# Other PSUM banks for the shift, the normed transposes and the layer state

**Trace summary.** How to read it: one execution, slowest core, us unless ns; L and a number is a source line. 1 busy time by engine, 2 the same in 40 slices (tenths; PEclk the granted TensorE clock), 3 DMA queues, 4 the chain that set the end, 5 groups by cost and what they waited for, 6 DMA issues and landing times. The chain is left out here.

```text
span 723.7 us, 13717 instructions
## 1 busy us (share of the span) xinstructions
PE 603.2 (83%) x5096; PEld 453.1 (63%) x5096; DVE 461.9 (64%) x928; ACT 375.8 (52%) x686; POOL 392.6 (54%) x268
## 2 busy tenths in 40 slices
PE   3548788998877988768898799998899988997877
PEld 3347678887755856456676557665566665575754
DVE  5745575371888036969887765888657877572333
ACT  3026755368424564636676466665638655545221
POOL 3584046014861039898997735888627877360000
PEclk9959999998989999989999999999999999999969
DMA  9934468575623400111101000110101010011001
GB/s 276 321 110 138 113 175 253 147 217 149 202 80 103 111 16 23 37 37 31 32 16 27 21 16 17 23 23 17 30 1 31 16 32 16 16 24 38 1 0 30
DMA packets 41148, 53.62 MB, mean 74 GB/s; under 512 B 5061, under 2 KB 29434, under 8 KB 41082
## 3 DMA queue, kind: packets, MB, share of 16 engines
q1 hardware_dynamic: 39034, 48.54, 24.5%
q0 software_dynamic: 2048, 4.20, 1.9%
HBM read 36.09 MB, written 9.18 MB: 63 GB/s over the span
## 5 line engine op out<-in xcount | busy, mean ns | idle before, releaser
L1503 PE MATMUL ps<-cst,arena 128*128 128x128 f32 x782 | 120.8, 287 | 57.6 <-POOL arena L838 12.8
L1503 PEld LDWEIGHTS ps<-cst,arena 128*128 128x128 f32 x782 | 91.7, 146 | 90.7 <-issue 46.9
L831 POOL TENSOR_TENSOR rn<-ssq,cst 128x16 f32<-128x16 f32 x32 | 94.9, 2964 | 63.0 <-DVE ssq L1345 62.3
L825 POOL TENSOR_TENSOR arena<-arena,tabs 128x512 f32<-128x512 f32 x64 | 95.2, 1508 | 9.9 <-ACT arena L928 9.9
L838 POOL TENSOR_TENSOR arena<-arena,rn 128x1024 f32<-128x1024 f32 x32 | 68.5, 2141 | 34.7 <-DVE arena L1336 31.9
L1327 DVE TENSOR_TENSOR arena<-arena,tabs 128x1024 f32<-128x1024 f32 x32 | 50.9, 1589 | 44.5 <-ACT arena L928 44.5
L1680 PE MATMUL ps<-wqkv,arena 128*128 128x512 f32 x128 | 66.6, 646 | 2.4 <-ACT arena L916 2.0
L791 POOL TENSOR_TENSOR arena<-arena 128x1152 f32<-128x1152 f32 x16 | 34.7, 2188 | 45.7 <-PE ps L1598 27.8
L998 ACT ACTIVATE arena<-ps,arena 128x128 f32<-128x128 f32 x184 | 52.3, 369 | 13.1 <-PE ps L1648 12.8
L928 ACT ACTIVATE arena<-ps 128x1024 f32<-128x1024 f32 x32 | 32.8, 1024 | 45.2 <-PE ps L1680 45.1
L1656 PE MATMUL ps<-arena 128*128 128x128 f32 x368 | 51.5, 285 | 2.8 <-ACT arena L1004 2.3
(11 more groups left out here) (190 smaller groups left out, 1297.4 us busy)
## 6 DMA issues: line engine op xcount, KB each, us to landing
arena<-in_pack SPq DMA_DIRECT2D x46, 515.0 KB, 3.9
arena<-arena SPq DMA_DIRECT2D x56, 130.0 KB, 2.3
slot_rows<-arena SPq DMA_DIRECT2D x2, 1472.0 KB, 11.5
arena<-slot_rows SPq DMA_DIRECT2D x46, 64.0 KB
out_rows<-arena SPq DMA_DIRECT2D x46, 64.0 KB
wqkv<-in_L_ffn_wqkv SPq DMA_DIRECT2D x1, 1536.0 KB
x<-in_x SPq DMA_DIRECT2D x4, 256.0 KB, 4.7
out<-x SPq DMA_DIRECT2D x4, 256.0 KB, 2.6
```

Source lines behind the costliest of these rows:

```text
L825: last = g.tensor_tensor(o[:, :, :, a:a + HD], q[:, :, :, c:c + HD], bc(tabs[:, l, 1, t, :, a:a + HD], 2, H1), ALU.mult)
L831: g.tensor_tensor(rn[:, b % 2], ssq[:, b % 2], mhalf, ALU.pow).then_inc(rn_ready, 1)
L1503: return nc.tensor.transpose(dst, src, ident)
```

**Timings so far.**

| | before |
|---|---|
| median of 3 runs | 717.49 us (716.91 to 721.6) |
| profiled execution | 725.51 us, span 723.7 us |
| mean granted clock of TensorE | 0.95 |
| busy: TensorE | 603.2 us, 83% |
| busy: VectorE | 461.9 us, 64% |
| busy: ScalarE | 375.8 us, 52% |
| busy: GpSimd | 392.6 us, 54% |

**Reference program.**

```python
xn = _layernorm(x)
x = x + _L0_attn_ref(xn, ...) + _L0_ffn_ref(xn, ...)
xn = _layernorm(x)
x = x + _L1_attn_ref(xn, ...) + _L1_ffn_ref(xn, ...)

def _layer(x, ...):               # _L1_ffn_ref: two layers of this
    h = shift_token(x)            # second half of the features from one token before
    q, k, v = jnp.split(h @ wqkv, 3, axis=-1)
    q, k = rotary_xpos(l2norm(q) * qs, l2norm(k) * ksc)
    o = local_attention(q, k, v)  # 8 heads of 64, windows of 64 and the one before
    x = x + o @ wo
    h = layernorm(shift_token(x)) * lg + lb
    a, g = jnp.split(h @ w1 + b1, 2, axis=-1)
    return x + (a * gelu(g)) @ w2 + b2
```

**Modification.** Four lines of bank numbers change. The shift goes from bank 3 to bank 0 for both sequences of a pair, the normed transposes from banks 6 and 7 to bank 3 for both, and the state transposes of the second layer from banks 3 and 7 to banks 1 and 3. The state transposes of the first layer's second pair go to bank 3 for both sequences (before, 3 and 7). Nothing that is computed changes, nor any engine's order.

```diff
-        SHIFT_BANK, HNT_BANK, OUT_BANK, STATE_BANK = (3, 3), (6, 7), (6, 7), (3, 7)
+        SHIFT_BANK, HNT_BANK, OUT_BANK, STATE_BANK = (0, 0), (3, 3), (6, 7), (1, 3)
         HIDDEN_BANKS = ((0, 1), (6, 7), (4, 5))
 
         def state_bank(b, inst):
 
-            return XT_BANK if inst == 0 and b < U else STATE_BANK[b % U]
+            return STATE_BANK[b % U] if inst else XT_BANK if b < U else STATE_BANK[1]
```

**Outcome.** New time over old: 0.971, so faster.

The kernel took 701.92 us (median of 6 runs, 696.23 to 702.46) against 719.55 us before in the same runs (median of 6, 716.91 to 722.25). The ratio is 0.971, 95% interval 0.966 to 0.975: 2.9% faster (the two medians alone differ by 2.5%). The profiled execution took 701.89 us, its span is 700.1 us. That of before took 725.51 us, 6 us over its median, so the 23.6 us between the two spans are more than the change gained. Ratios, and the medians beside them, leave out a few executions in a slower state: two with the shift moved alone, and two of before that were run beside the last two experiments.

A forecast was written before the change was run, and what follows sets the result against it. TensorE, working in order, was taken to set the pace in the layers. Removing 19.0 us of bank waits, less 2.4 and about 1 us added, nets 15.6 us; four fifths, 13 us, gives 704.5 us, range 698 to 713.

The forecast's parts named there:

- its largest term: Normed transposes' wait on banks 6 and 7 until VectorE has normalised the weighted values: 12.2 us in 7 places, to go.
- the waits of the normed transposes and of one state transpose: TensorE's waits for VectorE's normalising, 12.2 us in 7 places, one of them a state transpose; all to go.
- only norm_h, VectorE's layer norm ahead of the normed transposes, would be left to wait for: Normed transposes in bank 3: the scores' reader finishes ahead of norm_h, so only norm_h is waited for; no cost set.
- the rival in the prediction: VectorE and GpSimd are as full, so idling moves to score maximum, rotation and norm_h: 716 us; within 1% given 0.19.
- The discount to four fifths: Whole saving: VectorE has nearly as much work as TensorE in those steps, so 13 us counted of net 15.6 us.
- the net 15.6 us: TensorE's list: 19.0 us of waits removed, less 2.4 us at the shift and about 1 us at the scores.
- The added wait for ScalarE's copy of the raw projections: Shift waits until ScalarE has moved the raw projections out of bank 0: about 0.4 us, six times, 2.4 us.
- The state transposes: In bank 3 they hold the next scores for a copy, about 1 us by estimate; one wait for normalising goes.
- The forecast let VectorE copy the shift out of bank 0 while TensorE makes the scores: Bank 0 is next used by the output transposes, behind the scores, so the shift's copy has the scores' time to finish.

The follow-up runs named there:

- the last two experiments: Only the first, then only the second sequence's normed transposes of a pair moved to bank 3, against the kernel before: ratios 0.991 (711.49 us) and 0.987 (709.4 us).

**Why the prediction was right.**

The forecast was 704.5 us, 13 us saved, with a range of 698 to 713; the measured 701.92 us is in it, 17.6 us under the median of before in the same runs. The mechanism (waits of TensorE that hang on the banks) was right, and its largest term was sized too small.

**The main cause.** TensorE, which works in order, no longer stands at the normed transposes until VectorE has normalised the weighted values that lie in the same banks. With only these transposes moved to bank 3 the kernel took 0.975 of the time of before (0.970 to 0.980), the whole change 0.971 (0.966 to 0.975); between the starts of tile 10 and of tile 30 (of 32, counted from 0) they alone save 15.85 of the 19.62 us. Those intervals overlap, so the whole-kernel times do not tell the two kernels apart; the start times of the tiles do. There the shift, moved alone, saves 4.0 us apart from what the clock did.

**The step that was off: the waits of the normed transposes and of one state transpose were priced at their idle time, 12.2 us.** They were worth 17.5 us (15.85 with the normed transposes moved alone, and 1.64 with the state transposes moved alone). What was missed is the clock. The normed transposes of a pair's second sequence idled 2.06 us; behind that the granted clock was 0.52, and the four projections that follow took 3.4 to 3.6 us instead of 1.88. With all banks as before and TensorE merely kept at work for part of that wait, by six transposes that nobody reads, each of the three places got 1.69 us shorter, 5.1 us in all, and the kernel took 714.46 us against 719.59. The rows for this stood in the trace before, one step behind the ones that were read.

**That only norm_h, VectorE's layer norm ahead of the normed transposes, would be left to wait for held, but that wait was priced at nothing.** The second sequence's transposes still idle 1.08 us for norm_h, three times. VectorE by then works without a gap, and norm_h itself took 2.44 us there, beside an instruction of GpSimd, instead of 1.11: 1.33 us longer, more than the whole wait. So the rival in the prediction, that the idle time moves to VectorE's norm_h, came true for this much: of 2.06 us of idling 0.98 us was saved there. Besides, a wait of 0.77 us at the output projection in the same step went.

**The discount to four fifths** was put on the net 15.6 us because VectorE has nearly as much work as TensorE. At the shift, removing the scores' waits of 1.05 to 1.23 us and adding one of 0.33 us gave 0.64 and 0.81 us per step, and with the shift moved alone the same: 4.35 us in six steps, of some 4.8 us of idling, with 0.37 us given back at the next wait. There a discount of that size about fits. On the whole sum it does not: that 13 us came near 17.6 us is in part luck, since the clock (5.1 us) and the idling that stayed for norm_h (3.2 us) were both left out and work against each other. The added wait for ScalarE's copy of the raw projections was forecast at 2.4 us and measured 2.0 us.

**The state transposes** were forecast right in what goes (1.4 us) and wrong in what comes: the scores behind lost nothing, where about 1 us had been set against them. Moved alone they gain 1.64 us, once, and lose 0.10 us between tile 10 and tile 30.

**A cost that was not seen.** The forecast let VectorE copy the shift out of bank 0 while TensorE makes the scores. That holds only while there are scores. Behind the last tile there are none, and VectorE is busy with the linear attention. The output transposes, which share bank 0 with the shift, wait for its copy. TensorE's timeline after, and then with only the normed transposes moved, where the shift is in bank 3:

```profile
660.78 0.49 PE L1894 MATMUL ps<-xn,cst 128*128 128x192 f32 x2
662.71 0.63 PE L1503 MATMUL ps<-cst,arena 128*128 128x128 f32 x4 [1.44 <-DVE arena L1468]
664.02 1.67 PE L1768 MATMUL ps<-wo,arena 128*128 128x128 f32 x8 [0.69 <-ACT arena L970]
665.48 2.13 PE L1850 MATMUL ps<-arena 128*128 128x144 f32 x8
```

```profile
664.99 0.49 PE L1894 MATMUL ps<-xn,cst 128*128 128x192 f32 x2
665.32 0.60 PE L1503 MATMUL ps<-cst,arena 128*128 128x128 f32 x4
666.60 1.16 PE L1768 MATMUL ps<-wo,arena 128*128 128x128 f32 x8 [0.69 <-ACT arena L970]
667.60 1.15 PE L1850 MATMUL ps<-arena 128*128 128x144 f32 x8
```

The wait is 1.44 us, and the matmuls behind it ran slowly in that execution (2.13 against 1.15 us); with the shift moved alone the wait was there too (1.43 us), but those matmuls took 1.15 us. How much of the slow stretch belongs to the wait stays open.

**What stays open** is the rest of the stretch behind the last tile. From the start of that tile's values to the end it took 83.5 us before, 81.24 us after and 77.13 us with only the normed transposes moved, at mean granted clocks of 0.91, 0.95 and 0.98. In the six profiled kernels that keep the shift in bank 3 it spread from 77.1 to 83.5 us, so one execution of each does not tell what the change does there. Between the tiles the changed kernel gained 21.2 us (19.62, and 1.63 at the state transposes), its median 17.6 us. Where the other 3.6 us went is not shown, and by the whole kernel's time the shift and the state transposes add nothing that can be told from noise: 701.92 us with them, 701.46 us with the normed transposes moved alone.

**What to carry to other kernels.**

When a bank is shared, ask which reader on which engine empties it, and where that reader stands in its engine's list: a bank whose reader runs ahead of the data that the next writer needs anyway costs no wait. Price a wait on TensorE with the speed of the matmuls behind it, not with its idle time alone. Look at the end of the kernel separately: the work that hides a new wait in the middle may be missing there.

**What the runs showed of the hardware.**

**In these steps the clock fell behind waits of 2 us and more, not behind shorter ones.** Among the pairs between tile 10 and 30, the q and k projections behind the normed transposes ran at 1.88 us after no idling or 0.86 to 1.65 us of it, in every kernel; behind 2.06 to 2.07 us, and 3.33 us with only the first sequence's transposes moved, they took 2.79 to 3.58 us in all places but one (1.88 us, with the shift moved alone). In the places with 2.06 us TensorE had also waited 0.77 us for VectorE shortly before. This is no rule for other places: behind the last tile, with only the normed transposes moved, a wait of 2.08 us left the matmuls at full speed.

**VectorE and GpSimd held each other up.** Norm_h took 1.11 us in the kernel before, with no instruction of GpSimd beside it (timeline before):

```profile
507.00 1.11 DVE L1110 TENSOR_SCALAR arena<-arena,mv,rstd 128x128 f32<-128x128 f32 x4
```

It took 2.44 us at the second sequence in the changed kernel. There GpSimd was rotating at the same time (timeline after):

```profile
494.13 2.50 POOL L825 TENSOR_TENSOR arena<-arena,tabs 128x512 f32<-128x512 f32 x2
...
494.79 2.44 DVE L1110 TENSOR_SCALAR arena<-arena,mv,rstd 128x128 f32<-128x128 f32 x4
```

Where VectorE's rotation took 2.96 us instead of 1.22, it had begun 0.02 us after an instruction of GpSimd, ended 1.1 us after that one's end, and the next one of GpSimd took 2.26 us instead of 1.25 (timeline with only the second normed transposes moved):

```profile
497.92 1.90 POOL L838 TENSOR_TENSOR arena<-arena,rn 128x1024 f32<-128x1024 f32 x1
497.94 2.96 DVE L1327 TENSOR_TENSOR arena<-arena,tabs 128x1024 f32<-128x1024 f32 x1 [0.86 <-ACT arena L928]
...
499.78 2.26 POOL L825 TENSOR_TENSOR arena<-arena,tabs 128x512 f32<-128x512 f32 x1
```

The Trainium skill, "SBUF — State Buffer", section "Who interferes with whom", says that the two engines share a pair of ports as an exclusive lock, that a VectorE instruction with two SBUF inputs contends with a GpSimd instruction that reads SBUF, and that the order of issue decides who blocks. The rotation, which has two such inputs, agrees: where it began 0.10 us ahead of the same instruction of GpSimd (timeline before), it took 1.22 us, and that instruction 2.88 us, against 1.90 in the rows above.

```profile
362.36 1.22 DVE L1327 TENSOR_TENSOR arena<-arena,tabs 128x1024 f32<-128x1024 f32 x1 [0.86 <-ACT arena L928]
...
362.46 2.88 POOL L838 TENSOR_TENSOR arena<-arena,rn 128x1024 f32<-128x1024 f32 x1
```

Norm_h has one tensor as input, so that sentence does not cover it: that it is slower beside GpSimd is measured, the cause is not.
